# Stacked split products for the retention scores, with k and q laid out through DRAM, and a prologue ordered batch by batch

**Trace summary.** One profiled execution on the slowest core, in us unless ns is written; L12 is line 12 of the kernel. 1 busy time (PEld: TensorE's weight loads), 2 busy tenths in 40 slices (PEclk: granted clock), 3 DMA queues, 4 the chain that ended last, 5 costly groups with the idle time before them and its releaser, 6 DMA issues.

```text
span 333.8 us, 7721 instructions
## 1 busy us (share of the span) xinstructions
PE 254.9 (76%) x2991; PEld 194.8 (58%) x2991; DVE 231.1 (69%) x666; ACT 138.7 (42%) x291; POOL 145.1 (43%) x193
## 2 busy tenths in 40 slices
PE   0689899999997979997999979867379999930000
PEld 0367788988996747684778876333356766520000
DVE  2699965888997698869677675777862652322784
ACT  2587456233323342524546532000016657530565
POOL 9145474488888347211001222000275677571330
PEclk9999769999798799999999985999558999995555
DMA  7700000000000570000002222410001000004303
GB/s 224 301 0 3 3 3 4 2 4 4 3 4 2 190 315 0 1 2 0 0 3 63 66 63 65 114 30 1 2 14 28 7 0 17 20 8 131 120 0 126
DMA packets 14836, 16.20 MB, mean 49 GB/s; under 512 B 4016, under 2 KB 12336, under 8 KB 14288
## 3 DMA queue, kind: packets, MB, share of 16 engines
q1 hardware_dynamic: 13520, 14.99, 13.4%
q0 software_dynamic: 1280, 0.71, 0.9%
HBM read 12.14 MB, written 5.64 MB: 53 GB/s over the span
## 4 chain that ended last, share of the span: by engine, by line
PE 34%; DVE 14%; ACT 4%; DMA 3%; issue 2%; POOL 1%; SPq 0%; ACTq 0%; POOLq 0%; DVEq 0%
PE ring L1026 5%; PE ring L1018 4%; PE ring L707 3%; PE ring L923 3%; PE ring L909 2%; PE ring L960 2%; PE ybank L1018 2%; DMA Hb<-ys_dram 2%; DVE stats L1497 2%; ACT KD L1285 1%; PE ring L972 1%; PE ybank L923 1%; DVE P L1674 1%; PE ring L953 1%; ACT HT L1285 1%
## 5 line engine op out<-in xcount | busy, mean ns | idle before, releaser
L667 POOL DMA_INDIRECT VZB<-rows_dram,idx x20 | 21.0, 1049 | 44.5 <-DVE idx L1730 39.9
L791 PE MATMUL ybank<-PB,VZB 128*128 128x64 bf16 x768 | 33.4, 206 | 3.1 <-POOL PB L579 2.6
L791 PEld LDWEIGHTS ybank<-PB,VZB 128*128 128x128 bf16 x768 | 32.4, 109 | 4.3 <-POOL PB L579 3.1
L1184 ACT CAST PB<-P 128x512 bf16<-128x512 f32 x32 | 19.4, 618 | 28.0 <-DVE P L1450 28.0
L676 POOL DMA_INDIRECT ys_dram<-PB,SM x20 | 21.9, 1097 | 8.7 <-issue 4.6
L758 PE MATMUL ring<-QT,BIG 32*128 32x64 bf16 x768 | 23.4, 194 | 1.8 <-DVE P L1450 1.3
L1450 DVE TENSOR_TENSOR P<-ring,M 128x512 f32<-128x512 f32 x32 | 20.5, 681 | 5.5 <-PE ring L758 5.4
L758 PEld LDWEIGHTS ring<-QT,BIG 32*128 32x128 bf16 x768 | 22.3, 96 | 3.4 <-DVE BIG L1372 1.5
L579 POOL TENSOR_TENSOR PB<-P,PB 128x512 bf16<-128x512 f32 x16 | 19.9, 1246 | 9.4 <-ACT PB L1184 8.6
L549 POOL COPY VZB<-Hb 64x128 bf16<-64x128 bf16 x64 | 21.4, 334 | 3.6
L1255 ACT ACTIVATE M<-ring,VC 128x320 f32<-128x320 f32 x11 | 5.8, 527 | 41.0 <-PE ring L1018 40.9
(11 more groups left out here) (283 smaller groups left out, 681.1 us busy)
## 6 DMA issues: line engine op xcount, KB each, us to landing
BIG<-ew_dram SPq DMA_DIRECT2D x2, 2048.0 KB, 10.2
W<-w_dram SPq DMA_DIRECT2D x1, 1124.0 KB, 8.1
X<-x_dram SPq DMA_DIRECT2D x4, 256.0 KB, 5.5
ys_dram<-X SPq DMA_DIRECT2D x1, 1024.0 KB, 6.2
V<-rows_dram SPq DMA_DIRECT2D x1, 1024.0 KB, 5.7
KD<-ys_dram SPq DMA_DIRECT2D x4, 256.0 KB, 4.9
Hb<-ys_dram SPq DMA_DIRECT2D x4, 256.0 KB, 6.2
out_dram<-HT SPq DMA_DIRECT2D x4, 256.0 KB, 2.3
```

Of the source, the lines that this page charges most:

```text
L667: nc.gpsimd.indirect_dma_start(out=XE[:, pair_slot(r, k), :], out_offset=None, in_=rows, in_offset=bass.IndirectOffsetOnAxis(ap=idx[:, r, ...
L791: last = nc.tensor.matmul(y, VS[:, u % 2, i, wv, r, :], PP[:, wp, HG * (u % 2) + g, at:at + CS], start=(c % TC == 0 and r == wv == wp == 0 ...
L1184: nc.scalar.copy(PP[:, 0, n % 8, :], P32[:, n % 3, :]).then_inc(sem("phi_ready"), 1)
```

**Old kernel.**

| | before |
|---|---|
| time, median of 3 runs (range) | 337.29 us (336.68 to 339.61) |
| the profiled execution: its time, its span | 335.6 us, 333.8 us |
| mean granted TensorE clock | 0.878 of full speed |
| PE (matmul) busy | 254.9 us, 76% |
| PEld (weight load) busy | 194.8 us, 58% |
| DVE (VectorE) busy | 231.1 us, 69% |
| ACT (ScalarE) busy | 138.7 us, 42% |
| POOL (GpSimd) busy | 145.1 us, 43% |
| DMA | 16.20 MB in 14836 packets |

**Reference program.**

```python
h = _rmsnorm(x, ln1_w)
q = (h @ Wq.T).reshape(Bx, Tx, H, d)          # H = 16, d = 8
k = (h @ Wk.T).reshape(Bx, Tx, H, d)
v = (h @ Wv.T).reshape(Bx, Tx, H, d)
def step(S, qkv_t):                            # one token
    S = gamma[None, :, None, None] * S + k_t[..., :, None] * v_t[..., None, :]
    o_t = jnp.einsum('bhd,bhde->bhe', q_t, S)
...
```

**Patch.** The three part products of a score become one matmul: for each pair of heads, k is stacked on 48 rows (two heads of 8 rows, three parts each: high, high, low) against q stacked the same way (high, low, high), and the two heads' columns of k hold zeros outside their own 24 rows. A matmul sums over rows on chip, so the stacked layout needs rows moved to other partitions: the parts of q and k are written to DRAM and read back. For batches 0 and 1, k is read back in rows of 512 tokens (1 KB) into `KS` and expanded on chip by one VectorE and one ScalarE instruction; for batches 2 and 3 it is read back in runs of 64 tokens (128 bytes) straight to its place in `KE`, which GpSimd has zeroed. `KS` lies in the buffer of zeros that is stored to `ys` first. The prologue takes one batch after the other, a small first part of the constants is loaded ahead of the rest, and some memsets wait for the first scalars of the decay.

```diff
+PAIR_ROWS = 64
+SPLIT_WRITES = 4
+DENSE_BATCHES = 2
+EXPAND_AT = 2
+STACKED = [64, 128, 416, 704]
...
+        QP = YN[:].rearrange("p s c -> p (s c)").bitcast(BF16).rearrange("p (s w n) -> p s w n", s=2, w=2)
+        QS = QT[:].bitcast(BF16).rearrange("p (b g n) -> p b g n", b=2, g=4)
+        KE = BIG[:].bitcast(BF16).rearrange("p (b g c m) -> p b g c m", b=NB, g=4, c=TC)
+        KS = X1[:].rearrange("p t d -> p (t d)").bitcast(BF16).rearrange("p (b g n) -> p b g n", b=2, g=4)
...
+        def stacked(a, hh=None):
+
+            at = PAIR_ROWS * a
+            return slice(at, at + 2 * 3 * DH) if hh is None else slice(at + 3 * DH * hh, at + 3 * DH * (hh + 1))
+
+        def by_pair(dram, b, a):
+
+            return dram[b].rearrange("(a g q) w n -> a (q w) g n", a=2, g=4)[a]
...
-            sp.dma_start(C[:], consts).then_inc(sem("in_const"), 16)
+            sp.dma_start(C[:, 0:NFIRST], consts[:, 0:NFIRST]).then_inc(sem("in_vec"), 16)
+            sp.dma_start(W1[:], w1).then_inc(sem("in_w1"), 16)
             sp.dma_start(X[:, tiles(1), :], xv[:, tiles(1), :]).then_inc(sem("in_x1"), 16)
-            sp.dma_start(W1[:], w1).then_inc(sem("in_w1"), 16)
+            sp.dma_start(C[:, NFIRST:], consts[:, NFIRST:]).then_inc(sem("in_const"), 16)
...
             sp.wait_ge(sem("x1_zero"), 1)
             sp.dma_start(ys[0:N, :].rearrange("(p t) d -> p t d", p=P), X1[:]).then_inc(sem("ys_zeroed"), 16)
+
+            for b in range(NB):
+                sp.wait_ge(sem("q_ready"), b + 1)
+                sp.wait_ge(sem("qlo_ready"), b + 1)
+                sp.wait_ge(sem("k_ready"), b + 1)
+                sp.wait_ge(sem("klo_ready"), b + 1)
+                sp.dma_start(qs[b, :, 0:2, :], QP[:, b % 2, :, :]).then_inc(sem("splits_stored"), 16)
+                sp.dma_start(qs[b, :, 2, :], QP[:, b % 2, 0, :]).then_inc(sem("splits_stored"), 16)
+                sp.dma_start(ks[b, :, 0:3:2, :], KP[:, b % 2, :, :]).then_inc(sem("splits_stored"), 16)
+                sp.dma_start(ks[b, :, 1, :], KP[:, b % 2, 0, :]).then_inc(sem("splits_stored"), 16)
+                if b >= DENSE_BATCHES:
+                    continue
+                sp.wait_ge(sem("splits_stored"), 16 * SPLIT_WRITES * (b + 1))
+                if b:
+                    sp.wait_ge(sem("stacked"), STACKED[b - 1])
+                else:
+                    sp.wait_ge(sem("ys_zeroed"), 16)
+                for a in range(2):
+                    sp.dma_start(KS[stacked(a), b], by_pair(ks, b, a)).then_inc(sem("stacked"), 16)
+                for a in range(2):
+                    sp.dma_start(QS[stacked(a), b], by_pair(qs, b, a)).then_inc(sem("stacked"), 16)
+
+            sp.wait_ge(sem("splits_stored"), 16 * SPLIT_WRITES * NB)
+            for b in range(DENSE_BATCHES, NB):
+                sp.wait_ge(sem("ke_zero"), b - DENSE_BATCHES + 1)
+                sp.wait_ge(sem("stacked"), STACKED[b - 1])
+                for a in range(2):
+                    for hh in range(2):
+                        for g in range(NPAIR // 2):
+                            sp.dma_start(KE[stacked(a, hh), b, g, :, CS * hh:CS * (hh + 1)],
+                                         by_chunk(by_pair(ks, b, a)[3 * DH * hh:3 * DH * (hh + 1), g])).then_inc(
+                                             sem("stacked"), 16)
+                filled(sp, ("s", SB * (b - 1) - 1, HG - 1))
+                for a in range(2):
+                    sp.dma_start(QS[stacked(a), b % 2], by_pair(qs, b, a)).then_inc(sem("stacked"), 16)
...
-            nc.gpsimd.memset(VZ, 0.0).then_inc(sem("vz_zero"), 1)
+            nc.gpsimd.memset(VZ[:, 0, :], 0.0).then_inc(sem("vz_zero"), 1)
+            pool.wait_ge(sem("e1_ready"), 3)
+            nc.gpsimd.memset(VZ[:, 1:4, :], 0.0).then_inc(sem("vz_zero"), 1)
             nc.gpsimd.memset(X1[:], 0.0).then_inc(sem("x1_zero"), 1)
...
+            for b in range(DENSE_BATCHES, NB):
+                nc.gpsimd.memset(KE[:, b], 0.0).then_inc(sem("ke_zero"), 1)
...
             h_to_T(0)
-            h_to_T(1)
...
-                if b + 2 < NB:
-                    h_to_T(b + 2)
+                if b + 1 < NB:
+                    h_to_T(b + 1)
...
             def scores(u):
-                pe.wait_ge(sem("kexp_ready"), u // SB + 1)
-                pe.wait_ge(sem("kexp_act"), u // SB + 1)
-                pe.wait_ge(sem("qd_ready"), u // SB + 1)
+                b = u // SB
+                pe.wait_ge(sem("stacked"), STACKED[b])
+                if b < DENSE_BATCHES:
+                    pe.wait_ge(sem("k_expanded"), 2 * (b + 1))
...
                         for r in range(2):
-                            for wk, wq in PARTS:
-                                last = nc.tensor.matmul(bank(key)[:, (2 * i + r) * CS:(2 * i + r + 1) * CS],
-                                                        KE[rows32, wk, SC * u + i, 2 * r:2 * r + 2, :].rearrange(
-                                                            "p j s -> p (j s)"),
-                                                        QP[rows32, wq, at], start=(wk == wq == 0), stop=(wk == 1))
+                            last = nc.tensor.matmul(bank(key)[:, (2 * i + r) * CS:(2 * i + r + 1) * CS],
+                                                    KE[stacked(g // 2), b, 2 * (g % 2) + r, c % TC, :],
+                                                    QS[stacked(g // 2), b % 2, 2 * (g % 2) + r,
+                                                       (c % TC) * CS:(c % TC + 1) * CS],
+                                                    start=True, stop=True)
...
+            def expand_k(b):
+                act.wait_ge(sem("stacked"), STACKED[b])
+                nc.scalar.activation(KE[:, b, :, :, CS:2 * CS].rearrange("p g c s -> p (g c) s"),
+                                     KS[:, b].rearrange("p g (c s) -> p (g c) s", s=CS), ACT.Copy,
+                                     scale=const("pairhead", 1, 1)).then_inc(sem("k_expanded"), 1)
...
-                for w in range(2):
-                    last = nc.scalar.activation(KE[:, w, TC * b:TC * b + TC, HJ - 1, :],
-                                                KP[:, b % 2, w, :].rearrange("p (c s) -> p c s", s=CS), ACT.Copy,
-                                                scale=const("quad", HJ - 1, 1))
-                last.then_inc(sem("kexp_act"), 1)
+                if b == EXPAND_AT:
+                    expand_k(0)
...
+                if u == 0:
+                    expand_k(1)
...
+            def expand_k(b):
+                dve.wait_ge(sem("stacked"), STACKED[b])
+                ts(KE[:, b, :, :, 0:CS].rearrange("p g c s -> p (g c) s"),
+                   KS[:, b].rearrange("p g (c s) -> p (g c) s", s=CS), const("pairhead", 0, 1), None,
+                   ALU.mult).then_inc(sem("k_expanded"), 1)
...
-                for w in range(2):
-                    for j in range(HJ - 1):
-                        last = ts(KE[:, w, TC * b:TC * b + TC, j, :],
-                                  KP[:, b % 2, w, :].rearrange("p (c s) -> p c s", s=CS), const("quad", j, 1), None, ALU.mult)
-                last.then_inc(sem("kexp_ready"), 1)
-
+                if b + 3 < NB:
+                    rms_sum(b + 3)
+                if b == EXPAND_AT:
+                    expand_k(0)
```

More of the change, by code:

```diff
@@ L85 @@
 _at = 0
-for _name, _n in [("ident", 128), ("blockdiag", 128), ("headmean", 128), ("causal", CS), ("dist", CS),
-                  ("after", CS), ("same_tile", 128), ("later", 128), ("left", 1), ("quad", HJ),
+for _name, _n in [("ident", 128), ("eps6", 1), ("eps5", 1), ("blockdiag", 128), ("headmean", 128), ("causal", CS), ("dist", CS),
+                  ("after", CS), ("same_tile", 128), ("later", 128), ("left", 1), ("pairhead", 2),
                   ("head", H), ("keyhead", HJ), ("iota_a", SLOT_A), ("iota_b", 2 * SLOT_B), ("token_hi", NT), ("token_lo", 1),
-                  ("same_token", P), ("eps6", 1), ("eps5", 1), ("minus_half", 1), ("ones", 128)]:
+                  ("same_token", P), ("minus_half", 1), ("ones", 128)]:
     CONST[_name] = (_at, _n)
@@ L92 @@
 NCONST = _at
+NFIRST = CONST["blockdiag"][0]
 W1COLS = {n: (i * 128, 128) for i, n in enumerate(["q", "k", "v", "g", "o"])}
@@ L133, in job @@
         jobs.append((key, sem, value))
-    for b in range(2):
-        job(("hT", b), "hT_ready", b + 1)
+    job(("hT", 0), "hT_ready", 1)
     for b in range(NB):
@@ L139, in plan_psum @@
         job(("k", b), "klo_ready", b + 1)
-        if b + 2 < NB:
-            job(("hT", b + 2), "hT_ready", b + 3)
+        if b + 1 < NB:
+            job(("hT", b + 1), "hT_ready", b + 2)
         job(("kt", b), "kd_ready", b + 1)
@@ L284, in filled @@
             eng.wait_ge(bank_full[place[key]], number[key])
+        qs, ks = [nc.dram_tensor(f"{n}_dram", [NB, P, 3, T], BF16, kind="Internal").ap()
+                  for n in ("qsplit", "ksplit")]
         rows = nc.dram_tensor("rows_dram", [N, D + 2 * NE], F32, kind="Internal").ap()
@@ L441, in strips, with by_chunk @@
```

(91 more changed lines are left out.)

21 lines of the change are left out of this document (1 added, 20 removed).

**Forecast.** TensorE was taken to set the pace in the retention, with VectorE and GpSimd close behind late, and TensorE and VectorE both full in the prologue. Gains of 7 and 2 us summed to -9 us: 328 us, range 319 to 336.

**Effect.** Change in run time: -2.7%.

| | before | after |
|---|---|---|
| time, median of 4 runs each (range) | 338.22 us (336.68 to 339.61) | 328.53 us (327.76 to 330.69) |
| ratio after / before | | 0.9725, 95% interval 0.9656 to 0.9795 |
| the profiled execution: time, span | 335.6 us, 333.8 us | 330.69 us, 328.8 us |
| mean granted TensorE clock there | 0.878 | 0.85 |
| PE busy, instructions | 254.9 us, 2991 | 248.1 us, 2471 |

The change is worth 9.7 us by the medians. A second set of four runs of the kernel after, on another chip, gave 329.42 us against 338.01 us (ratio 0.9813, 0.9732 to 0.9894).

A forecast was written before the change was run, and what follows sets the result against it.

The forecast's parts named there:

- VectorE gates the first unit: End of the prologue: VectorE expands the last batch of k before it masks any score; part of the 2 us term.
- The start of the main stage: Prologue: VectorE's shorter expansion and a small first load of constants start the main stage earlier, worth 2 us.
- not more, as the projections still fill TensorE: Prologue: the earlier start of the main stage is limited to 2 us because projections keep TensorE full.
- 9.8 us for 3.3: Expansion of k: VectorE drops 24 instructions, 9.8 us, for two long ones estimated at 3.3 us together.
- The matmuls: Retention: dropping 512 of 768 score matmuls on TensorE's path gains 7 us.
- 15.5 us of issue time: Score matmuls: 512 fewer at 30 ns each, if one on 48 rows costs what one on 32 does.
- about half: Retention: VectorE and GpSimd, close behind TensorE, stop the matmuls' gain at about half of 15.5 us, counted as 7 us.
- The sum of -9 us: Whole kernel: 7 us from fewer matmuls and 2 us from the earlier main stage.
- The trips through DRAM: New loads: batch 0's stack by about 25 us, under later projections; batches 2 and 3 about 10 us each, with more than 20.
- way to the other side: Batches 2 and 3: sixteen small DMAs each land slowly, units 4 and 6 wait some 8 us each; about 343 us with later zeros.
- the 10 us that the prediction gave a batch: Batches 2 and 3: 3072 packets of 128 bytes each, 53 ns of an engine per packet, take about 10 us over 16 engines.
- the more than 20 us that the prediction gave a batch: Batches 2 and 3: each has more than 20 us available for its loads of about 10 us.

**Why the prediction was right, and which of its terms were not.**

**The main cause.** The measured gain of 9.7 us has two sources of about the same size: the main stage starts earlier, and it has 512 matmuls fewer. With these matmuls put back, the kernel after was still 1.1% faster than before (ratio 0.9889, 0.9783 to 0.9994), some 3.7 us, and the matmuls were worth 3.5 us; which is larger, the times don't settle. The first mask product, which opens the main stage, moved from 35.9 to 30.3 us, by 5.6 us, and stays at 30.3 us when the matmuls are put back. That start needs VectorE's relief and the new prologue together. With VectorE's expansion thinned alone in the kernel before (one of six instructions kept) the first mask product moved by 2.0 us, and the time not at all (ratio 0.9999, 0.9934 to 1.0064). With the new prologue alone it moved by 0.6 us (ratio 0.9936, 0.9893 to 0.9979). With the relief and the new order of the batches, but the constants in one load, it moved by 3.1 us, so the small first load gave the other 2.5 us there. Before, both TensorE and VectorE were full from 20 to 30 us. Relief of VectorE alone met TensorE's projections, whose end and first scores stayed at 31.3 us; an earlier start of TensorE alone met VectorE, for which it waited 2.0 us, and the first scores stayed at 31.4 us. Only with both did they come at 27.6 us. These places are read from one execution each, two of which began 0.7 to 1.0 us late, and by the times alone the pair isn't shown to be more than its parts. The prediction had seen both engines full there, and that VectorE gates the first unit.

**The start of the main stage, predicted 2 us.** The step "not more, as the projections still fill TensorE" failed. They did fill it, but began 2.7 us earlier (6.8 us against 9.5 us), and that came through: with the constants in one load again the kernel after took 2.3 us more (331.73 us against 329.42). The rest of the 5.6 us goes with VectorE's freed time, which the prediction named (9.8 us for 3.3) and then counted only within these 2 us. The 9.8 us themselves were read too high: the 24 instructions overlap, and their group was busy for 8.3 us. The two long instructions were cheaper than estimated, 0.75 and 0.86 us instead of 1.6 each, so the difference, 6.7 us, is near the 6.5 us forecast.

**The matmuls, predicted 7 us.** Of 15.5 us of issue time the prediction counted about half; that was twice what was measured. Put back into the kernel after, the 512 matmuls cost 3.5 us (332.95 us against 329.42; the intervals against before, 0.9783 to 0.9994 and 0.9732 to 0.9894, overlap, and the traces put the MLP 4.1 us later). A matmul on 48 rows does hold the engine about as long as one on 32, 30 ns against 28 at full clock. But from 60 to 92 us VectorE is busy for 29.2 of 32 us and GpSimd for 27.9, and TensorE's waits there, 3.9 us, are all for these two; the prediction's "about half" was nearer to a quarter. Also, TensorE's clock was granted at 0.84 on average between its levels of 1.2 and 2.4 GHz in this stretch, against 0.95 before and 1.00 with the matmuls put back, where it was busy for 30.7 us instead of 28.0. So part of what the shorter stream saves comes back as slower matmuls: the products with v held TensorE for 17.1 us there, against 14.2 with the matmuls put back. What this did to the total was not measured apart; by estimate at most 2.8 us, since VectorE stood idle no longer than that in these 32 us. The sum of -9 us came out right because a term that was too large stood beside one that was too small; in that the number is luck.

**The trips through DRAM.** The stacked k and q of the first batch (0) landed at 25.3 us, as predicted (25), but not wholly under other work: VectorE stood idle 1.7 us for it, then ScalarE's half of the expansion (2.0 us) kept VectorE waiting 1.8 us for the last batch's q. The prediction's way to the other side, late loads of batches 2 and 3, did not come about. Their small DMAs, sixteen to a batch, took 13.5 and 14.4 us to issue, more than the 10 us that the prediction gave a batch from its packets. The issuing queue of the kernel after:

```profile
37.36 13.53 SPq L549 DMA_DIRECT2D BIG<-ksplit_dram  x16
50.93 1.00 SPq L554 DMA_DIRECT2D QT<-qsplit_dram  x2
55.26 14.39 SPq L549 DMA_DIRECT2D BIG<-ksplit_dram  x16
69.70 1.09 SPq L554 DMA_DIRECT2D QT<-qsplit_dram  x2
```

The second sixteen could be issued only when all rows of batch 2 had landed, so these were there by 55.3 us, 17.9 us after their first issue. TensorE came to batch 2 at 59.2 us and to batch 3 at 77.0 us, and no matmul waited for a DMA. But of the more than 20 us that the prediction gave a batch, 3.9 us were left for batch 2.

**What was given back, and not foreseen.** Of 8.3 us of lead at the third batch's group mean (92.2 us after, 100.5 before) 5.0 are left at the first matmul of the MLP. On the way a chain of tiny VectorE instructions makes the group norm's scale. VectorE before, then after:

```profile
102.64 0.24 DVE L1395 SCALAR_TENSOR_TENSOR small<-small 128x1 f32<-128x1 f32 x1
...
104.79 0.56 DVE L1400 TENSOR_TENSOR small<-small,VC 128x1 f32<-128x1 f32 x1
105.38 0.49 DVE L1401 SCALAR_TENSOR_TENSOR small<-small,VC 128x1 f32<-128x1 f32 x1
```

```profile
96.24 0.94 DVE L1459 SCALAR_TENSOR_TENSOR small<-small 128x1 f32<-128x1 f32 x1
...
99.08 0.96 DVE L1464 TENSOR_TENSOR small<-small,VC 128x1 f32<-128x1 f32 x1
100.08 1.19 DVE L1465 SCALAR_TENSOR_TENSOR small<-small,VC 128x1 f32<-128x1 f32 x1
```

Three instructions on one element per partition take 3.09 us after and 1.29 us before, 1.8 us more. GpSimd, after, is at work beside all three:

```profile
94.45 2.71 POOL L641 TENSOR_TENSOR PB<-P,PB 128x512 bf16<-128x512 f32 x2
...
98.77 2.49 POOL L661 TENSOR_TENSOR X<-X 128x512 f32<-128x512 f32 x2
```

The same lines are slow in the second trace of the kernel after, and in that of the kernel before with less expansion, which lost its 2.0 us here. TensorE's next output projection (`W,YG`) takes what VectorE makes behind this chain; before, it was there in time, and after, TensorE waited for it. Before, then after:

```profile
111.22 1.58 PE L809 MATMUL ring<-W,YG 128*128 128x128 f32 x8
```

```profile
104.91 2.05 PE L872 MATMUL ring<-W,YG 128*128 128x128 f32 x8 [1.65 <-DVE YG L1473]
```

Just before it, at its last products with v, TensorE still leads by 8.2 us; here it leads by 6.3, after standing idle for 1.65 us. From here to the MLP it takes 3.36 us after and 2.00 before, at a granted clock of 0.50 against 0.76, which is the other 1.4 us. Nothing was run on this chain or on the clock here, so both causes are read from the traces only.

**What stays open.** The size of VectorE's relief inside the finished change: putting the old expansion back cost 10.7 us, but some 5 us of it were VectorE instructions held by GpSimd's zeroing. A version without that hold was not tried, nor one that shortens the wait for batch 0's stack, nor VectorE's relief and the new prologue together without the stacking, which would tell what the trips through DRAM cost.

**What to carry to other kernels.**

Where two engines are full in the same stretch, relief of either one alone may measure as little or nothing; price the pair, by the first instruction of the next stage (here 2.0 and 0.6 us alone, 5.6 together). Matmul issue time taken from a stage in which VectorE is already busy for 9 of 10 us is worth a fraction of itself (here 11.5 us of issue gave 2.5 us between the third unit and the last). Before adding a memset to an idle GpSimd, look at what VectorE runs beside it.

**What the runs showed of the hardware.**

GpSimd can hold VectorE for the length of a whole GpSimd instruction. A VectorE tensor_scalar on 8 fp32 elements per partition lasted 5.67 us instead of 0.17, to the end of a GpSimd memset of 6.93 us that had begun 1.3 us earlier. A bf16 tensor_scalar of 342 ns lasted 3.67 us beside a memset of 3.5 us. Beside the first of these memsets VectorE's tensor_tensor on 128x512 fp32 kept its 0.69 us; beside GpSimd instructions that read (tensor_tensor), tiny VectorE instructions with two inputs in SBUF lasted 0.94 to 1.19 us (0.16 to 0.22 us elsewhere in the same trace).

The Trainium skill, on its page "SBUF — State Buffer", in "Who interferes with whom", says that VectorE and GpSimd share a pair of SBUF ports as an exclusive lock, that whoever issues first has it for the whole instruction, that tensor_scalar can take it, and that a VectorE instruction with two SBUF inputs contends only with GpSimd instructions that read. The traces here agree as far as they reach: 5.67 us beside a memset that had begun first for tensor_scalar, no hold beside it for tensor_tensor (0.69 us), and about 1 us beside a GpSimd tensor_tensor of 1.2 to 1.4 us. No run here shows VectorE holding GpSimd.
